# The first attention's scores on 64 rows per head, with the maxima added as a product, in an eight-layer transformer kernel

## The edit

Query and key weights are no longer padded: they are loaded as 256 by 256 matrices and projected without repetition. Four selector matrices of zeros and ones, made on GpSimd, place the split parts: 32 products (four for each pair of heads) give each head 64 rows, queries as high, low, high, low and keys as high, high, low, low. The copies of these products (`stacked`) then hold all four terms of a split product, so that one product of 64 rows gives the scores. The scores are computed twice: with the queries on the partitions for the maxima, and with the keys on the partitions for the exponentials. The maxima are turned by a product with the identity, split into two parts and added onto the second scores by a product with `picked`; one exponential of 128x1024 then writes the probabilities where the product with the values reads them. The sums of absolute values of r1's weights move to ScalarE after f1's transpose, as do the steps that make `o` ternary; the other ternary steps move later in VectorE's program, and four heads of r1's mask move from f3 to b0. Some semaphores are merged without moving what waits for them.

```diff
-        low_rows = sb("low_rows", [P, 1])
+        row_marks = sb("row_marks", [P, 22])
+        low_rows, low_half, head_rows, group_rows = row_marks[:, 0:1], row_marks[:, 1:2], row_marks[:, 2:6], row_marks[:, 6:22]
...
-        row_neg = sb("row_neg", [P, 2 * TILES, 2, TT])
+        row_neg = sb("row_neg", [P, TILES, TT, STRIP])
...
-        exps = big[:, 4096:6144].rearrange("p (n u q k) -> p n u q k", n=2, u=2, q=TT)
...
+        picked = w2_high[:, 0:2, :].rearrange("p a (i n) -> p (a i) n", n=P)
+        neg_high, neg_rows = ret_high, ret_low
+        chosen = [joined(q[:, 2:4, :]) for q in (q_high, q_both, k_high, k_low)]
+        stacked = [joined(w2_low[:, 2 * n:2 * n + 2, :]) for n in range(4)] + [joined(w2_high[:, 2 * n:2 * n + 2, :]) for n in (1, 2, 3)] + [joined(xT_high[:])]
...
+        PAIRS = (SE[:, 0:2, :], XYP[:], SE[:, 2:4, :])
+        CHOSEN_BANKS = [(SE[:, 2, :], SE[:, 3, :], O0[:], O1[:])[n % 4] for n in range(8)]
+        QK_BANKS = {"a0": ((XB, YB),), "r1": ((SE[:, 0, :], SE[:, 2, :]), (SE[:, 1, :], SE[:, 3, :]))}
...
-            sp.dma_start(W["a0_q"][:], tiles_of("a0_q", CT)).then_inc(sem["a0_q_in"], 16)
+            sp.dma_start(W["a0_q"][:, :, 0:C], tiles_of("a0_q", CT)).then_inc(sem["a0_q_in"], 16)
...
+            pool.memset(row_neg[:], 0.0).then_inc(sem["ones"], 1)
...
+            pool.wait_ge(*sem.at("ident_in", 16))
+            pool.wait_ge(*sem.at("low_in", 16))
+            for n, of in enumerate(chosen):
+                pool.tensor_tensor(of.rearrange("p (a g r) -> p a g r", a=8, g=4), ident[:].rearrange("p (a g r) -> p a g r", a=8, g=1).to_broadcast([P, 8, 4, DIM]),
+                                   group_rows[:, 4 * n:4 * n + 4].rearrange("p (a g r) -> p a g r", a=1, r=1).to_broadcast([P, 8, 4, DIM]),
+                                   ALU.mult).then_inc(sem["chosen"], 1)
+            pool.wait_ge(*sem.at("ones", 2))
+            pool.tensor_tensor(picked, ones[:].rearrange("p (i n) -> p i n", i=1).to_broadcast([P, QUADS, P]),
+                               head_rows.rearrange("p (i n) -> p i n", n=1).to_broadcast([P, QUADS, P]), ALU.mult).then_inc(sem["chosen"], 1)
...
-            act.dma_start(W["a0_k"][:], tiles_of("a0_k", CT)).then_inc(sem["a0_k_in"], 16)
-            act.dma_start(low_rows[:], T["low_rows"]).then_inc(sem["low_in"], 16)
+            act.dma_start(row_marks[:], T["row_marks"]).then_inc(sem["low_in"], 16)
+            act.dma_start(W["a0_k"][:, :, 0:C], tiles_of("a0_k", CT)).then_inc(sem["a0_k_in"], 16)
...
             x_turned("a0")
-            heads_high("a0")
+            act.wait_ge(*sem.at("a0_q", 1))
+            copy(joined(q_high[:, 0:2, :]), XB, "a0_q_high")
+            act.wait_ge(*sem.at("a0_k", 1))
+            copy(joined(k_high[:, 0:2, :]), YB, "a0_k_high", scale=K_SCALE["a0"])
...
+            for n in (0, 2, 4, 6):
+                act.wait_ge(*sem.at("a0_chosen", n + 1))
+                copy(stacked[n], CHOSEN_BANKS[n], "a0_stacked_act")
+
+            def neg_turned(o):
+                act.wait_ge(*sem.at("a0_negT", o + 1))
+                copy(neg_high[:, o, :], O0[:, 0:S], "a0_neg_high")
+
+            def exp(n, pair):
+
+                act.wait_ge(*sem.at("a0_scoresT", n + 1))
+                act.activation(probs[:, n // 2, 2 * (n % 2):2 * (n % 2) + 2].rearrange("p i k t -> p i (k t)"), PAIRS[pair], ACT.Exp).then_inc(sem["a0_exp"], 1)
...
+            neg_turned(0)
+            exp(0, 1)
+            exp(1, 2)
+            neg_turned(1)
+            exp(2, 2)
+            exp(3, 0)
+            out_of(0)
+            neg_turned(2)
+            exp(4, 0)
+            exp(5, 1)
+            out_of(1)
+            neg_turned(3)
+            exp(6, 2)
+            exp(7, 0)
+            out_of(2)
+            out_of(3)
...
+            act.wait_ge(*sem.at("r1_in", 16 * 7))
+            for j, n in enumerate("qkvo"):
+                w = joined(r1_raw[n][:])
+                act.activation(big[:, 4096 + 1024 * j:4096 + 1024 * j + w.shape[-1]], w, ACT.Abs, scale=0.5 if n in "qk" else 1.0, accum_out=abs_sum[:, j:j + 1]).then_inc(sem["abs_sum"], 1)
...
+            mask_exps(range(4, 8))
...
+            o_raw, o_steps = joined(r1_raw["o"][:]), "r1_o_scaled"
+            act.wait_ge(*sem.at("mean_cols", 5))
+            act.wait_ge(*sem.at("ret_inverse", 1))
+            act.activation(o_raw, o_raw, ACT.Identity, scale=ret_scale[:, 3:4], bias=round_cols[:, 0:1]).then_inc(sem[o_steps], 1)
+            act.wait_ge(*sem.at(o_steps, 1))
+            act.activation(o_raw, o_raw, ACT.Relu, bias=round_cols[:, 1:2]).then_inc(sem[o_steps], 1)
...
-            mask_exps(range(4, HEADS))
+            mask_exps(range(8, HEADS))
...
+            act.wait_ge(*sem.at(o_steps, 2))
+            act.activation(o_raw, o_raw, ACT.Relu, scale=-1.0, bias=round_cols[:, 2:3]).then_inc(sem[o_steps], 1)
+            act.wait_ge(*sem.at(o_steps, 3))
+            act.activation(joined(ternary["o"][:]), o_raw, ACT.Identity, scale=-1.0, bias=round_cols[:, 3:4]).then_inc(sem["r1_o_ternary"], 1)
...
+            def maximum(n, pair):
                 dve.wait_ge(*sem.at("a0_scores", n + 1))
-                dve.tensor_reduce(row_neg[:, n], SE[:, 2 * (n % 2):2 * (n % 2) + 2, :].rearrange("p u (q k) -> p u q k", q=TT), AX.X, ALU.max,
+                dve.tensor_reduce(row_neg[:, n // 2, :, 2 * (n % 2):2 * (n % 2) + 2].rearrange("p t u -> p u t"), PAIRS[pair].rearrange("p u (q k) -> p u q k", q=TT), AX.X, ALU.max,
                                   negate=True).then_inc(sem["a0_neg"], 1)
...
+            def neg_low(o):
+
+                dve.wait_ge(*sem.at("a0_neg_high", o + 1))
+                dve.scalar_tensor_tensor(out=neg_rows[:, o, :], in0=neg_high[:, o, :].bitcast(F32), scalar=low_half[:, 0:1], in1=O0[:, 0:S], op0=ALU.mult, op1=ALU.add).then_inc(sem["a0_neg_rows"], 1)
...
+            def stack(n):
+                dve.wait_ge(*sem.at("a0_chosen", n + 1))
+                dve.tensor_copy(stacked[n], CHOSEN_BANKS[n]).then_inc(sem["a0_stacked_dve"], 1)
+
+            dve.wait_ge(*sem.at("a0_q_high", 1))
+            dve.tensor_tensor(joined(q_both[:, 0:2, :]), XB, joined(q_high[:, 0:2, :]).bitcast(F32), ALU.subtract).then_inc(sem["a0_q_both"], 1)
+            keys_low("a0", 0)
+            stack(1)
+            stack(3)
+            maximum(0, 0)
+            stack(5)
+            maximum(1, 1)
+            stack(7)
+            neg_low(0)
+            maximum(2, 2)
+            maximum(3, 0)
+            maximum(4, 0)
+            neg_low(1)
+            maximum(5, 1)
+            maximum(6, 1)
+            neg_low(2)
+            maximum(7, 2)
+            neg_low(3)
+            dve.wait_ge(*sem.at("f0_scaled", CT))
+            divided(0)
+            dve.wait_ge(*sem.at("f0_sums", 1))
+            dve.scalar_tensor_tensor(out=W["f0"][:], in0=XB[:, 0:C].rearrange("p (a c) -> p a c", a=1).to_broadcast([P, CT, C]), scalar=-1.0 / C,
+                                     in1=W["f0"][:], op0=ALU.mult, op1=ALU.add).then_inc(sem["f0_centred"], 1)
             divided(1)
-            abs_sums("vo")
-            dve.wait_ge(*sem.at("abs_sum", 4))
-            dve.tensor_scalar(abs_sum[:, 0:2], abs_sum[:, 0:2], 0.5, None, ALU.mult).then_inc(sem["abs_halved"], 1)
...
             raw_start("f1")
-            weight_means()
-            scale_ternary("q")
-            round_ternary("q")
+            dve.wait_ge(*sem.at("r1_in", 16 * 7))
             dve.tensor_tensor(norm_root[:, 0, :], normw[:], normw[:], ALU.mult).then_inc(sem["norm_sq"], 1)
...
-            scale_ternary("k")
-            round_ternary("k")
+            weight_means()
+            scale_ternary("q")
+            round_ternary("q")
             scale_ternary("v")
-            round_ternary("v")
             dve.wait_ge(*sem.at("b0_k", 1))
             dve.wait_ge(*sem.at("b0_in", 16 * 8))
             for c in range(CT):
                 dve.tensor_scalar(wk[:, c, :], SE[:, 3, c * S:(c + 1) * S], bk[:, c:c + 1], 0.5, ALU.add, ALU.mult).then_inc(sem["b0_k_out"], 1)
-            scale_ternary("o")
+            scale_ternary("k")
...
-            round_ternary("o")
+            round_ternary("k")
             dve.wait_ge(*sem.at("b0_pv", 2))
             dve.tensor_copy(attT[:, 1, :], SE[:, 2, 0:S]).then_inc(sem["b0_attT"], 1)
+            round_ternary("v")
...
+            def choose(n):
+
+                c, at = n // 4, slice(P * (n % 4), P * (n % 4) + P)
+                to = CHOSEN_BANKS[n]
+                for m, (of, by) in enumerate(((q_high, chosen[0]), (q_both, chosen[1]), (k_high, chosen[2]), (k_low, chosen[3]))):
+                    ins = pe.matmul(to[:, S * (m // 2):S * (m // 2) + S], by[:, at], of[:, c, :], start=m % 2 == 0, stop=m % 2 == 1)
+                ins.then_inc(sem["a0_chosen"], 1)
+
+            half_rows = [slice(64 * u, 64 * u + 64) for u in range(2)]
+
+            def scores(n, pair):
+
+                for q in range(TT):
+                    for u in range(2):
```

(174 more changed lines are left out.)

143 lines of the change are left out of this document (43 added, 100 removed).

## What the kernel has to compute

```python
# a0: 16 heads of 16 channels, 256 tokens
q = (hidden_states @ Wq.T).reshape(B, S, NUM_HEADS, HEAD_DIM).transpose(0, 2, 1, 3)
k = (hidden_states @ Wk.T).reshape(B, S, NUM_HEADS, HEAD_DIM).transpose(0, 2, 1, 3)
v = (hidden_states @ Wv.T).reshape(B, S, NUM_HEADS, HEAD_DIM).transpose(0, 2, 1, 3)
scores = jnp.einsum('bhqd,bhkd->bhqk', q, k) * SCALE
probs = jax.nn.softmax(scores, axis=-1)
attn = jnp.einsum('bhqk,bhkd->bhqd', probs, v)
attn = attn.transpose(0, 2, 1, 3).reshape(B, S, HIDDEN)
return attn @ Wo.T
...
# r1: its four weight matrices become ternary
def _weight_quant(w):
    scale = 1.0 / jnp.clip(jnp.mean(jnp.abs(w)), 1e-05, None)
    q = jnp.clip(jnp.round(w * scale), -1.0, 1.0) / scale
    return w + jax.lax.stop_gradient(q - w)
```

## Baseline

| | before |
|---|---|
| time, median of 3 runs | 211.28 us |
| profiled execution, its own time | 211.54 us |
| span of its slowest core (core 6) | 209.6 us |
| spans of the eight cores | 201.7 to 209.6 us |
| granted TensorE clock of core 6 (share of full speed) | 0.931 |
| TensorE, VectorE, ScalarE, GpSimd busy | 86%, 57%, 40%, 25% of the span |

### Profiler output for the unedited kernel

One profiled execution on the slowest core, in us unless ns is written; L12 is line 12 of the kernel. 1 busy time (PEld: TensorE's weight loads), 2 busy tenths in 40 slices (PEclk: granted clock), 3 DMA queues, 4 the chain that ended last, 5 costly groups with the idle time before them and its releaser, 6 DMA issues.

```text
span 209.6 us, 3367 instructions; the slowest of 8 cores (201.7 to 209.6 us)
## 1 busy us (share of the span) xinstructions
PE 180.6 (86%) x1322; PEld 147.8 (71%) x1322; DVE 120.0 (57%) x273; ACT 83.4 (40%) x183; POOL 52.1 (25%) x48
## 2 busy tenths in 40 slices
PE   7769799977957898997799699997959988799993
PEld 6548576744845676787576589975847876679992
DVE  2213573868797696767775634454368837244432
ACT  0213675861043572296234144341146654013330
POOL 5102799000237000379931300013030000110000
PEclk9988967999996999999957999999995899999998
DMA  5999899700000000000000000000662002400001
GB/s 106 281 174 276 235 311 378 182 11 3 0 0 0 3 0 0 0 0 3 0 3 0 2 0 3 0 0 18 152 109 28 0 3 63 87 0 3 0 0 50
DMA packets 21790, 13.02 MB, mean 62 GB/s; under 512 B 12944, under 2 KB 19984, under 8 KB 21776
## 3 DMA queue, kind: packets, MB, share of 16 engines
q1 hardware_dynamic: 17808, 11.24, 20.6%
q10 hardware_dynamic: 3968, 1.58, 3.0%
HBM read 11.25 MB, written 1.57 MB: 61 GB/s over the span
## 4 chain that ended last, share of the span: by engine, by line
PE 60%; DVE 14%; DMA 10%; ACT 8%; issue 3%; POOL 2%; ACTq 0%; SPq 0%; POOLq 0%
PE SE L1041 11%; PE O L975 6%; PE SE L1074 5%; DMA w_a_k<-in_a_k 5%; PE O L1133 4%; PE XY L1113 4%; PE O L1050 4%; PE SE L975 4%; PE O L999 3%; PE SE L1010 2%; PE SE L1100 2%; DMA k_high_plain<-k_tokens 2%; ACT mask L427 2%; PE SE L1266 2%; ACT big L480 1%
## 5 line engine op out<-in xcount | busy, mean ns | idle before, releaser
L975 PE MATMUL SE<-ones 128*128 128x256 f32 x110 | 29.8, 413 | 1.1 <-POOL ones L351 1.1
L975 PEld LDWEIGHTS SE<-ones 128*128 128x128 f32 x110 | 21.6, 206 | 4.0 <-POOL ones L351 1.1
L327 POOL TENSOR_TENSOR rstd<-spread_of,half_pow 128x1 f32<-128x1 f32 x12 | 7.1, 593 | 61.6 <-DVE spread_of L619 61.6
L975 PE MATMUL O<-ones 128*128 128x256 f32 x72 | 19.4, 428 | 0.0
L975 PEld LDWEIGHTS O<-ones 128*128 128x128 f32 x72 | 15.4, 217 | 3.2 <-issue 0.6
L1050 PE MATMUL O<-w_high,hid_parts 128*128 128x256 f32 x64 | 13.9, 286 | 0.8 <-DVE hid_parts L724 0.8
L722 DVE TENSOR_TENSOR heads_out<-SE,heads_out 128x256 f32<-128x256 f32 x16 | 6.8, 424 | 11.6 <-ACT heads_out L459 11.2
L1041 PE MATMUL SE<-xT_high,w_high 128*128 128x256 f32 x64 | 13.1, 286 | 0.3
L738 DVE TENSOR_REDUCE row_neg<-SE 128x4 f32<-128x1024 f32 x8 | 9.7, 1221 | 6.1 <-PE SE L1100 6.1
L480 ACT ACTIVATE big<-SE,row_neg 128x256 f32<-128x256 f32 x32 | 12.4, 488 | 1.3 <-DVE row_neg L738 1.3
L1041 PE MATMUL SE<-xT_low,w_high 128*128 128x256 f32 x64 | 12.9, 282 | 0.0
(11 more groups left out here) (236 smaller groups left out, 404.0 us busy)
## 6 DMA issues: line engine op xcount, KB each, us to landing
w_low_raw<-in_w SPq DMA_DIRECT2D x2, 1024.0 KB, 9.8
w_a<-in_w SPq DMA_DIRECT2D x1, 1024.0 KB, 13.8
w_a_q<-in_a_q SPq DMA_DIRECT2D x1, 512.0 KB, 6.7
w_a_k<-in_a_k ACTq DMA_DIRECT2D x1, 512.0 KB, 11.0
ternary_q_raw<-in_r_q SPq DMA_DIRECT2D x1, 512.0 KB, 6.4
ternary_k_raw<-in_r_k SPq DMA_DIRECT2D x1, 512.0 KB, 7.1
ternary_o_raw<-in_r_o SPq DMA_DIRECT2D x1, 512.0 KB, 8.1
w_a_v<-in_a_v SPq DMA_DIRECT2D x1, 256.0 KB, 8.9
```

The lines of the kernel that those rows point to most:

```text
L327: pool.tensor_tensor(rstd[:, t:t + 1], spread_of[:, t:t + 1], half_pow[:, t:t + 1], ALU.pow).then_inc(sem[f"{p}_rstd"], 1)
L975: pe.matmul(to[:, 0:2 * P], ones[:], ones[:].rearrange("p (a n) -> p a n", a=1).to_broadcast([P, 2, P]), start=True, stop=True)
```

## Forecast, written ahead of the run

Slowest core bound by a load and TensorE, then a loop through three engines. Gains of 5, 4.5, 1.8 and 4 x 0.41 less 0.9 were put at 12.5 us, 1.5 given back: 200 us, range 195 to 206.

## Timing with the edit

Run time went down by 4.1%.

The changed kernel is faster: 0.959 times the time before, 95% interval 0.953 to 0.966, so 7 to 10 us less. The two others of the changed kernel took 201.57 and 203.55 us, against 211.28 us before.

A forecast was written before the change was run, and what follows sets the result against it.

The forecast's parts named there:

- The start of a0: Before a0's first maximum: unpadded weights halve loads and query/key matmuls; maximum near 17 us instead of 22.2, 5 us gained.
- The loop: a0, first maximum to last attend: VectorE then paces, some 21.5 us instead of 26, so 4.5 us gained.
- The clock in the loop: A clock near 0.8, allowed for together with late GpSimd selectors by giving back 1.5 us.
- the way to slower that the prediction named: a0: selectors and round trips keep TensorE waiting, clock stays 1.2 GHz, 24.6 us of work doubles; about 222 us, slower 0.04.
- f1: Path to f1's residual: ternary q leaves it, GpSimd's bias takes over near 58.8 us; 1.8 us of 4 gained.
- f1 to f3: Ahead of f3's transpose copy: the ternary o steps cost 0.9 us.
- The mask: r1's mask: four exponentials move ahead, taking 4 x 0.41 off the 4.49 us.
- Late selectors on GpSimd: a0's selectors made late on GpSimd: allowed for, with a clock near 0.8, by giving back 1.5 us.

## Afterwards

### Why the prediction was right in its number, and where it failed

The prediction was 200 us in a range of 195 to 206, and 201.6 and 203.6 us came. The main cause of the gain was not the one it gave. It let a0 earn 9.5 us, 4.5 of them in the loop of scores, maxima and exponentials, and the moved weights and mask of r1 about 2.5; these terms add up to 12.0 us, not to the 12.5 it used. With r1's weights and mask put back, the new scores alone took 207.55 us, 3.7 us under before; with that move alone, and the old scores, two executions took 205.93 and 207.88 us, 5.3 and 3.4 us under. The main cause is the move (two weight copies on ScalarE went with it): behind a0 the kernel with the move alone has the same stretches as the full change on all eight cores, 5.48, 26.28 and 12.65 us where they were 7.9, 27.3 to 28.1 and 14.0 (from a0's to f1's residual, to f3's, to r1's masked scores). That is 5 of the 7.4 us that a typical core gained.

- **The start of a0: 5 us predicted, 2.3 measured on the middle core.** The mechanism was right: unpadded weights halve loads and products. The size came from the slowest core, whose first maximum was at 22.2 us: its keys landed at 12.6 us, 1.0 to 2.4 us behind those of the other cores, and its clock was at 0.80 to 0.86 between 10 and 20 us, so that the products behind the keys took 7.1 us where the others took 5.45. On the seven others the first maximum stood at 18.1 to 19.6 us, and it is at 15.9 to 17.3 us on all eight now. The value product now starts 4.7 us earlier on core 4; of that the placing products and the stacking take about 2 us back.
- **The loop: 4.5 us predicted, 0.5 measured at full clock. This is the step that failed.** The loop runs from VectorE's first row maximum to a0's residual, 27.76 us before and 27.21 after. The prediction took VectorE for the pace and summed its work, 21.5 us (its terms give 21.1) instead of 26 up to the last product with the values. The 26 is the slowest core's, whose clock had fallen in it; at full clock this part took 23.1 us before and 23.15 after, and VectorE was busy for 13.8 of the 23.15. What the sum had wrong is the wait: ahead of the four splits of the maxima alone VectorE waits 3.1 us. The maxima of every two half tiles go through TensorE, ScalarE, VectorE and TensorE again before the exponentials may start. With as many products of an early tile instead, so that the second scores do not wait for the split maxima, the loop fell from 27.2 to 24.0 us on cores at full clock, and the part that was summed to 20.0. This round trip, worth 3.2 us, stands where the transposes of the probabilities and their copies stood before.
- **The clock in the loop: allowed for as part of 1.5 us, and larger.** It fell to 1.2 GHz (0.50) in the loop on six of eight cores, for 3.4 to 10.2 us, and on two before; those loops took up to 30.15 us instead of 27.2. So the way to slower that the prediction named, waits that hold the clock at 1.2 GHz through the stage, came in part. Before the fall on core 3 TensorE was busy 2.02 of 3 us. With its waits filled by products of ones, seven of eight cores kept 1.00 and loops of 27.5 to 27.7 us. The Trainium skill (TensorE: Matmul & The Clock Gate, section "A second HAM failure mode: psum-queue depth-cycling") describes a kernel whose short pauses between groups of matmuls made the clock swing between half and full rate. By that rule the trace agrees: no pause in the loop was over 1.2 us, on core 3, whose clock fell, and on core 4, whose clock held, and filling the pauses stopped the falls on seven of eight cores. The longest pause does not decide it: the loop before had one of 1.4 us, and six of eight cores kept their clock. Why two cores with the same pauses kept theirs after the change stays open.
- **f1: 1.8 us predicted, 2.4 measured.** As forecast, GpSimd's bias takes over from ternary q and ends the wait, at 52.1 us on the slowest core, 8.4 us ahead of the old residual. But it had been priced at its 1.73 us beside ternary q on VectorE, and without that pass at its side it takes 1.28.
- **f1 to f3: 0.9 us of loss predicted for the steps of `o` on ScalarE, 1.3 us of gain measured.** The steps are in the chain (1.14 and 1.15 us), but from b0's to f3's residual nothing was lost (5.06 us before and after), and the product of b0's queries and keys went from 4.90 to 3.71 us: before, TensorE waited 2.99 us for VectorE ahead of it, since ternary q held up f1's residual, and the clock fell on all eight cores; now it waits 0.79 us, and the clock stays at 1.00 in that stretch on all of them. The prediction did not look at the clock behind a0. The gain is the clock's: on two cores of the kernel without the wait for the maxima, where late loads held up f1's residual and the clock fell once, for 3.4 us, the new order took 27.98 us, and the old one took 27.3 to 27.7 on its six cores with one such fall. So at equal clock the new order is 0.3 to 0.7 us longer.
- **The mask: 1.6 us predicted, 1.4 measured,** for the four exponentials that left f3. In b0, where they went, they stand in the chain with 1.58 us.
- **Late selectors on GpSimd: feared, not seen.** The four are ready at 13.7 us on the slowest core, and the first placing product starts at 14.3 us, behind the value product and the split of the keys.

That the number held is in part luck, in a range of 11 us: on the middle core a loop that was 4 us too good and a start too large by 2.7 us were partly made up by 2.8 us that f1 and the stretch to f3's residual gave beyond their terms.

Eight wide exponentials take 1.02 us each for 1024 columns where four took 1.57 us, yet the loop gained 0.5 us in all: ScalarE waits for the scores. The Trainium skill (Perfetto Trace Analysis, section "Optimizing Scalar/DVE Operations") says that grouping into larger operations helps throughput if the engine is saturated. The trace agrees with the condition: ScalarE was idle 4.9 us ahead of six of these exponentials.

### What to carry to other kernels

A loop that passes several engines is priced by its longest round trip, not by one engine's sum of work: here three engines had less to do, and the loop got 0.5 us shorter. Count how often each tile crosses from engine to engine before and after. A term that is read from the slowest core holds that core's own clock and its late loads: read the same stretch on all cores before it enters a sum. When an edit joins two changes, look for stretches that have the same length on every core; they show which of them earns the time before anything is run.

### What the runs showed of the hardware that was not expected

Moving 3 us of VectorE's work out of TensorE's way gave back a clock as well: TensorE's wait ahead of b0's transposes went from 2.99 to 0.79 us, and over the stretch from f1's to f3's residual the granted clock was 0.88 to 0.94 on all cores before and 1.00 on all cores after.

A VectorE pass over 128x1024 that took 0.69 us by itself took 1.64 to 1.65 us beside GpSimd's addition of the bias, on all eight cores, and that addition 1.73 us instead of 1.28.

Time won in a stage can be lost at once to a load: with the wait for the maxima gone, VectorE stood for 3.6 us before four small loads at the end of the DMA queue on one core, and f1's residual came 2.2 us late; on none of the eight cores of the changed kernel's trace, nor of the one before, was that residual held up by them.

And TensorE stood for up to 3.6 us in the loop where the profile shows no releaser, eight times in the traces of the changed kernel (taken twice) and of the kernels without the wait and with the pauses filled, each time until 1.4 to 1.5 us after a 16 KB packet of the instruction queue had landed, while the loads kept the DMA engines busy. That it waited for instructions is not tested.
